# Sums over the states as accumulating transpositions on TensorE, and half of the FFN products on GpSimd

## The chip, the cores and the metric

The kernel runs on one core of a Trainium2 chip. A core has five engines with queues of their own: TensorE (PE; its weight loads are shown as PEld), VectorE (DVE), ScalarE (ACT), GpSimd (POOL) and SyncE (SP, which here only issues DMAs). The metric is the device time of one launch in microseconds, the median of several runs.

## The reference

Two layers of gated cross-attention and feed-forward on x of 4 x 256 tokens of 256 features (1024 tokens), with a context of 4 x 256 x 128. Each result is added to x with the tanh of a gate:

```
x += tanh(g_xattn[0]) * attention(layernorm(x), ctx)       # 128-wide q, k of ctx
x += tanh(g_ffn[0])   * ffn(layernorm(x))                  # ternary weights, silu(gate) * up, rms norm, projection
x += tanh(g_xattn[1]) * ssm(ctx, z=layernorm(x))           # state-space model, 256 channels, 16 states
x += tanh(g_ffn[1])   * moe(layernorm(x))                  # 64 experts, top 8, capacity 128

ssm:  state = state * exp(delta * A) + (delta * u) * B     # for each channel and each of 16 states, along time
      y = sum over states of state * C ;  y = (y + D * u) * silu(z)
ffn:  h = silu(gate) * up ;  out = project(rms_norm(h))    # 1024 hidden features
```

## The kernel before, in words

The stage that the change touches runs from about 73 to 204 us. In it the scans of the state-space model and the FFN of the first layer run side by side.

The scans are 64 steps: 4 phases (two halves of the tokens, two halves of the 256 channels) of 16 states. A step is a 128 channels x 512 tokens tile. For step k, ACT makes the decay `exp(delta*A)` (`decay`, L852, a ring of three tiles `dA`), DVE multiplies du, kept in PSUM bank 5 by `keep_du` (L830) at the start of each phase, by the row of B (L1540) and scans (L1545, a ring of four tiles `hs`). POOL multiplies two steps at a time by C (`product`, L590) into `prod`. PE sums the products of a phase into bank 3, and ACT copies the sum to `y_buf` (`keep_y`, L859). The rows of B and C are spread over the partitions by DMAs of 512 KB that SP issues in a written order: for each pair q, `b_load(q + 3)`, then `c_load(q + 2)` (L439, L445). The second waits until POOL's product q is done, and whatever stands behind it in SP's queue waits too. Every second unit SP also loads the weights of two experts (L451, L453), 590 KB.

A unit f (16 of them) is four steps and one of the sixteen FFN products. PE makes gate and up of the unit (`gate_up`, L1148, 12 matmuls) into banks 7 and 0. ACT makes `silu(gate)` (L890), for which it loads one table and afterwards the one of exp again. Then `h = silu(gate) * up` is made by DVE (`hidden`, L1553) if f is in `ON_DVE`, straight from bank 0, after the four steps of the unit (in the last unit after two); otherwise ACT copies up to SBUF (L892) and POOL multiplies (`pool_hidden`, L603). ACT squares h (`square`, L872); the square of a product made by DVE stands at the end of ACT's own unit, that of one made by POOL in the unit behind, ahead of its silu. POOL adds the squares up (`add_square`, L609), and PE projects h (`project`, L1121) one unit later.

All orders are written out by hand, one queue for each engine, with semaphores. PE's order in unit f is `gate_up(f)`, `project(f-1)`, `sum_late(f-1)`, `sum_early(f)`. In the kernel before POOL adds two of the four products of a unit (`add_pair`, L595), so PE has three sums in a unit, each a matmul with the identity as weights (`sum_state`, L1094, 128x512 f32, which the trace shows as two passes), and in every fourth unit the skip term (L1115).

Behind the scans x2 (x after the first FFN) is normalised and turned (`turn_x2`, L1194), the gates silu(z) are made by ACT (L917), `gated` on DVE multiplies y with them (L1619), and PE makes the router's logits in two halves of the tokens (L1213, L1221) and the new x (`own_part` L1204, `add_y` L1229). DVE's `select` (L1634) finds the top 8 of each token.

Then 64 experts run in rounds of 8, three of each round (`ON_PE`) added by PE with a 0/1 matrix `places`, which DVE makes by comparing `token` with a column of row numbers (`places_of`, L1750); `token` is a row of the numbers of the tokens. For the others POOL issues a scattering DMA (L676), and for all a gathering one (L665).

## Time and profile before

| | |
|---|---|
| median of 3 runs | 419.31 us (418.42 to 420.87) |
| profiled execution, own time | 418.04 us |
| its span, first to last instruction | 416.3 us |
| busy in the span | PE 346.2, DVE 312.0, POOL 280.6, ACT 263.1 us |
| mean clock granted to TensorE | 0.929 of full |

The profile is of one execution. Busy times count the engine's own instructions. A row of the timeline has its start, its duration, the engine, the line of the kernel, the operation, out<-in with shapes, and in brackets the engine's idle time just before it with what ended it. Matmuls overlap: where n of them stand in one row, the distance between starts is (duration - that of one) / (n - 1).

### The profile page before, as it was taken

The page shows a single profiled execution, that of the slowest core. Times are in us where ns is not written, and L with a number is a line of the kernel's source. Part 1 is how long each engine was busy: PE and PEld are TensorE (multiplying, and loading weights), DVE is VectorE, ACT ScalarE, POOL GpSimd, SP SyncE. Part 2 cuts the span into 40 slices and gives each one's busy share as a digit, 9 for nine tenths or more (in the row PEclk, how much of TensorE's full clock was granted, in tenths as well). Part 3 has the DMA queues.
Part 4 walks back from the last instruction along what each step waited for, and adds up shares of the span by engine and source line. Part 5 has one row for each costly group of instructions (what it writes and reads, how often), then busy time and mean ns, then how long its engine had stood idle before and what let it go on. Part 6 is the DMA issues. An engine that isn't in the chain of part 4 may idle for free.

```text
span 416.3 us, 7203 instructions
## 1 busy us (share of the span) xinstructions
PE 346.2 (83%) x2010; PEld 252.7 (61%) x2019; DVE 312.0 (75%) x696; ACT 263.1 (63%) x530; POOL 280.6 (67%) x228
## 2 busy tenths in 40 slices
PE   3945964699789889989985189999999999999990
PEld 2431652255346345545674178889988798998870
DVE  2999899989999999899889946555454535354555
ACT  0899999999978887797274344454445454445410
POOL 4200025699998999999623578878787887877740
PEclk9995895699999999999999579999999999999996
DMA  8930503569999999899101339888988888874567
GB/s 226 374 120 0 158 8 101 189 222 296 276 302 302 286 306 305 283 309 293 68 2 40 107 108 212 222 211 237 217 210 219 206 219 198 218 151 96 88 107 245
DMA packets 63482, 80.52 MB, mean 193 GB/s; under 512 B 7058, under 2 KB 43714, under 8 KB 63458
## 3 DMA queue, kind: packets, MB, share of 16 engines
q1 hardware_dynamic: 53456, 64.43, 49.6%
q0 software_dynamic: 8832, 15.74, 18.7%
q10 hardware_dynamic: 1170, 0.08, 0.3%
q8 instruction: 10, 0.16, 0.2%
q14 instruction: 14, 0.11, 0.1%
HBM read 70.13 MB, written 10.09 MB: 193 GB/s over the span
## 4 chain that ended last, share of the span: by engine, by line
PE 32%; POOL 18%; ACT 14%; DVE 14%; DMA 12%; issue 7%; SPq 2%; DVEq 0%; POOLq 0%; ACTq 0%
PE bank L1303 10%; POOL ssm L590 9%; PE bank L1341 8%; PE bank L1296 5%; DMA ssm<-routed,idx 5%; PE bank L1283 3%; DMA arena<-in_L_ffn_w_gate_up 3%; DVE bank L1540 2%; DVE ssm L1545 2%; POOL ffn L609 2%; POOL sums L676 2%; POOL ssm L595 2%; DMA ssm<-bc_rows 2%; DMA du<-sums 2%; ACT ssm L751 1%
## 5 line engine op out<-in xcount | busy, mean ns | idle before, releaser
L665 POOL DMA_INDIRECT ssm<-routed,idx x64 | 66.0, 1031 | 21.8 <-issue 13.7
L1545 DVE TENSOR_TENSOR_SCAN ssm<-ssm,bank 128x512 f32<-128x512 f32 x64 | 78.1, 1221 | 3.3 <-issue 1.0
L590 POOL TENSOR_TENSOR ssm<-ssm,bc_buf 128x1024 f32<-128x1024 f32 x31 | 73.0, 2356 | 7.3 <-DVE ssm L1545 3.4
L676 POOL DMA_INDIRECT sums<-ssm,idx x40 | 67.1, 1677 | 13.4 <-issue 9.8
L1770 DVE SCALAR_TENSOR_TENSOR ssm<-ssm,bank 128x96 f32<-128x96 f32 x64 | 20.0, 312 | 73.7 <-ACT ssm L964 73.6
L1303 PE MATMUL bank<-ssm,wguT 128*128 128x256 bf16 x576 | 72.4, 272 | 0.0
L1303 PEld LDWEIGHTS bank<-ssm,wguT 128*128 128x128 bf16 x576 | 56.1, 97 | 11.9 <-DVE ssm L1762 0.3
L964 ACT ACTIVATE ssm<-bank 128x96 f32<-128x96 f32 x64 | 16.0, 250 | 73.8 <-PE bank L1341 73.8
L1094 PE MATMUL bank<-ssm,ident 128*128 128x512 f32 x98 | 48.2, 605 | 8.1 <-POOL ssm L590 5.0
L1341 PE MATMUL bank<-arena,ssm 128*128 (+1 forms) x256 | 53.3, 331 | 1.6 <-ACT ssm L947 1.1
L1148 PE MATMUL bank<-xs,wguT 128*128 128x512 bf16 x185 | 45.2, 393 | 5.3 <-POOL xs L574 4.6
L852 ACT ACTIVATE ssm<-delta,A_sb 128x510 f32<-128x510 f32 x64 | 43.8, 713 | 7.3 <-DVE ssm L1545 7.1
L554 POOL TENSOR_SCALAR rstd<-mv 128x4 f32<-128x4 f32 x8 | 2.3, 288 | 63.6 <-DVE mv L1404 51.6
L1341 PEld LDWEIGHTS bank<-arena,ssm 128*128 128x128 f32 x256 | 40.9, 193 | 3.6 <-issue 2.2
L1148 PEld LDWEIGHTS bank<-xs,wguT 128*128 128x128 bf16 x192 | 19.0, 100 | 34.0 <-issue 12.6
L1296 PE MATMUL bank<-arena,ssm 96*128 (+1 forms) x128 | 39.1, 387 | 0.5 <-ACT ssm L951 0.5
L1094 PEld LDWEIGHTS bank<-ssm,ident 128*128 128x128 f32 x98 | 17.6, 190 | 27.9 <-POOL ssm L590 10.9
L1283 PE MATMUL bank<-ident,ssm 128*128 128x128 f32 x128 | 26.0, 285 | 7.1 <-DMA ssm<-routed,idx 7.1
L947 ACT ACTIVATE ssm<-bank 128x256 f32<-128x256 f32 x64 | 24.5, 383 | 11.2 <-PE bank L1283 11.2
L1540 DVE TENSOR_TENSOR bank<-bank,ssm 128x512 f32<-128x512 f32 x44 | 29.9, 680 | 1.6 <-ACT bank L830 1.1
L957 ACT ACTIVATE ssm<-bank 128x256 f32<-128x256 f32 x64 | 24.5, 383 | 6.9 <-PE bank L1296 4.0
L1283 PEld LDWEIGHTS bank<-ident,ssm 128*128 128x128 f32 x128 | 22.8, 198 | 8.4 <-DMA ssm<-routed,idx 8.3
(227 smaller groups left out, 685.3 us busy)
## 6 DMA issues: line engine op xcount, KB each, us to landing
bc_buf<-bc_rows SPq DMA_DIRECT2D x32, 512.0 KB, 4.5
ssm<-bc_rows SPq DMA_DIRECT2D x22, 512.0 KB, 5.4
arena<-in_L_ffn_gate_proj SPq DMA_DIRECT2D x32, 192.0 KB
arena<-in_L_ffn_up_proj SPq DMA_DIRECT2D x32, 192.0 KB
arena<-in_L_ffn_down_proj SPq DMA_DIRECT2D x32, 192.0 KB
B_last<-bc_rows SPq DMA_DIRECT2D x10, 512.0 KB, 5.5
sums<-zero_f SPq DMA_DIRECT2D x1, 2304.0 KB, 14.0
arena<-in_L_ffn_w_gate_up SPq DMA_DIRECT2D x1, 2048.0 KB, 11.5
```

The source lines that it names most:

```text
L590: pool.tensor_tensor(prod[:, a:b, :], hs[:, a:b, :], C_buf[:, a:b, :], ALU.mult).then_inc(s.prod_ok, 1)
L665: pool.indirect_dma_start(out=xe[:, k, :], out_offset=None, in_=routed, in_offset=bass.IndirectOffsetOnAxis(ap=idx2[:, k, 0:1], axis=0)).t ...
L676: pool.indirect_dma_start(out=sums, out_offset=bass.IndirectOffsetOnAxis(ap=idx2[:, k, 1:2], axis=0), in_=ye[:, k, :], in_offset=None, com ...
L852: act.activation(part(dA[:, k % 3, 0:1], (L, 2), (1, L - 1), offset=1), part(delta[:, h, 0:1], (L, 2), (1, L - 1), offset=th * 512 + 1), A ...
L1094: pe.matmul(bank[3][:, :], ident[:, :], prod[:, a, :], start=first, stop=False, skip_group_check=True).then_inc(s.sum_ok, 1)
L1148: ins = pe.matmul(bank[(7, 0)[g]][:, :], wguT[:, kc, hc * P + g * H:hc * P + g * H + P], xs[:, part3, kc, th * 512:th * 512 + 512], start= ...
L1283: ins = pe.transpose(of_input()[:, t * P:t * P + P], part(xe[:, k, 0:1], (2, P), offset=t), ident[:, :])
L1296: pe.matmul(of_result(), hhT[0:I, k % 2, :], w_dn[:, bass.ds(slot, 1), :], start=True, stop=True).then_inc(s.m_y_ps, 1)
L1303: ins = pe.matmul(bank[4 + j // 2][:, (j % 2) * D:(j % 2) * D + D], places[:, which, j, :], ye_parts[:, which, c, :], start=False, stop=Fa ...
L1341: ins = pe.matmul(bank[1][:, 0:2 * I], xeT[:, k % 2, t * P:t * P + P], w_gu[:, :, bass.ds(slot, 1), t * I:(t + 1) * I], start=t == 0, stop ...
L1540: dve.tensor_tensor(x[:, :], bank[5][:, :], B_buf[q % 3][:, k % 2, :], ALU.mult).then_inc(s.dBu_ok, 1)
L1545: dve.tensor_tensor_scan(hs[:, k % 4, :], dA[:, k % 3, :], x[:, :], 0.0, ALU.mult, ALU.add).then_inc(s.scan_ok, 1)
```

## The change

The four products of a unit are summed on PE without POOL's pair sums. Each product is transposed into bank 3 in four pieces of 128 x 128 (`matmul` with `is_transpose`, the product as weights, the identity moving), accumulating, so that bank 3 and `y_buf` hold y with time on the partitions; the skip term is made in the same layout. Behind the scans `turn_y` turns y back on PE into banks 0, 3, 6 and 7, and `gated` reads it there. `add_pair` and its semaphore are gone. `ON_DVE` holds the odd units, so POOL makes the products of units 0, 2, ..., 14. `mean_over_deviation(3, 1)` moves ahead of the second `gated`. `token` becomes a row of 16-bit floats.

```diff
@@ -54,7 +54,7 @@
 PHASES = 4
 STEPS = PHASES * DS
 UNITS = STEPS // 4
-ON_DVE = tuple(f for f in range(UNITS) if f % 4)
+ON_DVE = tuple(f for f in range(UNITS) if f % 2)
 PAIRS = STEPS // 2
 
 
@@ -119,7 +119,7 @@
         self.xs_rest = sem("xs_rest")
         self.xs_lo = sem("xs_lo")
         self.scan_ok = sem("scan_ok")
-        self.pair_ok = sem("pair_ok")
+        self.y_turned = sem("y_turned")
         self.last_ok = sem("last_ok")
         self.hsq_ok = sem("hsq_ok")
         self.ss_sb = sem("ss_sb")
@@ -344,7 +344,7 @@
         hhT = part(ssm_flat, (P, 2), (1, P), offset=4096)
         ye = part(ssm_flat, (D, NX), (1, D), offset=4608)
         idx2 = sb("idx2", [P, NX, 2], I32)
-        token = part(xin[:, 0, 0, 0:1], (1, TOK))
+        token = part(xin[:, 0, 0, 0:1], (1, TOK // 2)).bitcast(F16)
         places = part(wguT[:, 0, 0:1], (1, 3 * TOK)).rearrange("p (b j m) -> p b j m", b=3, m=P)
         ye_parts = part(ssm_flat, (1, 9 * D // 2), offset=6656).bitcast(BF16).rearrange("p (b c d) -> p b c d", b=3, d=D)
         ye_rest = part(ssm_flat, (1, D), offset=7808)
@@ -368,6 +368,10 @@
         def of_result():
 
             return bank[3][:, 0:D]
+
+        def y_of(c, h):
+
+            return bank[((0, 3), (6, 7))[c][h]][:, :]
 
         def x3_of(j):
 
@@ -582,17 +586,9 @@
                 pool.wait_ge(s.scan_ok, 2 * q + 2)
                 a, b = 2 * (q % 2), 2 * (q % 2) + 2
                 f = q // 2
-                if q % 2 == 1 and f > 0:
-                    pool.wait_ge(s.sum_ok, 3 * f)
-                elif f > 0:
-                    pool.wait_ge(s.pair_ok, f)
-                    pool.wait_ge(s.sum_ok, 3 * f - 2)
+                if f > 0:
+                    pool.wait_ge(s.sum_ok, 4 * f - 2 + 2 * (q % 2))
                 pool.tensor_tensor(prod[:, a:b, :], hs[:, a:b, :], C_buf[:, a:b, :], ALU.mult).then_inc(s.prod_ok, 1)
-
-            def add_pair(f):
-
-                pool.wait_ge(s.prod_ok, 2 * f + 2)
-                pool.tensor_tensor(prod[:, 2, :], prod[:, 2, :], prod[:, 0, :], ALU.add).then_inc(s.pair_ok, 1)
 
             def pool_hidden(f):
 
@@ -626,7 +622,6 @@
                 product(2 * f + 1)
                 if f == 0:
                     pool_hidden(0)
-                add_pair(f)
             add_square(UNITS - 2)
             add_square(UNITS - 1)
             product(PAIRS - 2)
@@ -855,7 +850,7 @@
 
             def keep_y(p):
 
-                act.wait_ge(s.sum_ok, 12 * (p + 1) + (1 if p == 3 else 0))
+                act.wait_ge(s.sum_ok, DS * (p + 1))
                 act.activation(y_buf[:, p % 2, (p // 2) * 512:(p // 2) * 512 + 512], bank[3][:, :], ACT.Copy).then_inc(s.y_sb, 1)
 
             def keep_projection():
@@ -1088,31 +1083,35 @@
                     ins = pe.transpose(dst[:, c, :], pv[:, k, c * P:c * P + P], ident_b[:, :])
                 ins.then_inc(s.quantT_ps, 1)
 
-            def sum_state(f, a, ready, count, first=False):
-
-                pe.wait_ge(ready, count)
-                pe.matmul(bank[3][:, :], ident[:, :], prod[:, a, :], start=first, stop=False, skip_group_check=True).then_inc(s.sum_ok, 1)
+            def sum_state(a, first=False):
+
+                for t in range(4):
+                    ins = pe.matmul(bank[3][:, t * P:t * P + P], prod[:, a, t * P:t * P + P], ident[:, :], start=first and t == 0, stop=False,
+                                    is_transpose=True, skip_group_check=True)
+                ins.then_inc(s.sum_ok, 1)
 
             def sum_early(f):
 
                 if f % 4 == 0 and f > 0:
                     pe.wait_ge(s.y_sb, f // 4)
-                sum_state(f, 1, s.prod_ok, 2 * f + 1, first=f % 4 == 0)
+                pe.wait_ge(s.prod_ok, 2 * f + 1)
+                sum_state(0, first=f % 4 == 0)
+                sum_state(1)
 
             def sum_late(f):
 
                 if f < UNITS - 1:
-                    sum_state(f, 3, s.prod_ok, 2 * f + 2)
-                    sum_state(f, 2, s.pair_ok, f + 1)
+                    pe.wait_ge(s.prod_ok, 2 * f + 2)
                 else:
-                    sum_state(f, 0, s.prod_ok, 2 * f + 1)
-                    sum_state(f, 2, s.last_ok, 1)
-                    sum_state(f, 3, s.last_ok, 1)
+                    pe.wait_ge(s.last_ok, 1)
+                sum_state(2)
+                sum_state(3)
                 if f % 4 == 1:
                     p = f // 4
                     pe.wait_ge(s.skip_ok, 2)
-                    t = slice((p // 2) * 512, (p // 2) * 512 + 512)
-                    pe.matmul(bank[3][:, :], skip_diag[:, p % 2, :], u[:, p % 2, t], start=False, stop=False, skip_group_check=True)
+                    for t in range(4):
+                        a = (p // 2) * 512 + t * P
+                        pe.matmul(bank[3][:, t * P:t * P + P], u[:, p % 2, a:a + P], skip_diag[:, p % 2, :], start=False, stop=False, skip_group_check=True)
 
             def project(f):
 
@@ -1237,10 +1236,21 @@
                         ins = pe.matmul(bank[7][:, j * E:j * E + E], (tri if i == j else ones_b)[:, :], mask_b[:, i, :], start=i == 0, stop=i == j)
                 ins.then_inc(s.pos_ps, 1)
 
+            def turn_y(c):
+
+                pe.wait_ge(s.y_sb, 4)
+                pe.wait_ge(s.xn4T_sb, 4 * c)
+                for h in halves:
+                    for t in range(4):
+                        ins = pe.transpose(y_of(c, h)[:, t * P:t * P + P], y_buf[:, h, c * 512 + t * P:c * 512 + t * P + P], ident[:, :])
+                    ins.then_inc(s.y_turned, 1)
+
             turn_x2(0)
+            turn_y(0)
             logits_of_x2(0)
             turn_x2(1)
             own_part(0)
+            turn_y(1)
             logits_of_y(0)
             add_y(0)
             logits_of_x2(1)
@@ -1597,7 +1607,7 @@
 
             dve.wait_ge(ld_C[1], 16 * (PAIRS // 2))
             dve.wait_ge(s.scan_ok, STEPS)
-            dve.wait_ge(s.sum_ok, 3 * (UNITS - 1))
+            dve.wait_ge(s.sum_ok, 4 * (UNITS - 1))
             dve.tensor_tensor(prod[:, 2:4, :], hs[:, 2:4, :], C_buf[:, 2:4, :], ALU.mult).then_inc(s.last_ok, 1)
             mean_squares(1, bank[7])
             coefficient(0, 2)
@@ -1613,14 +1623,14 @@
             dve.tensor_copy(d_eh[:, :], d_e[:, :]).then_inc(s.diag_ok, 1)
             def gated(c, h):
 
-                dve.wait_ge(s.y_sb, 2 * c + 2)
+                dve.wait_ge(s.y_turned, 2 * c + h + 1)
                 dve.wait_ge(s.z_sb, 4 * c + 2 * h + 2)
                 c2 = slice(c * 512, c * 512 + 512)
-                dve.scalar_tensor_tensor(out=u[:, h, c2], in0=y_buf[:, h, c2], scalar=tg[:, 1:2], in1=xnT[:, h, c2], op0=ALU.mult, op1=ALU.mult).then_inc(s.y2_sb, 1)
+                dve.scalar_tensor_tensor(out=u[:, h, c2], in0=y_of(c, h), scalar=tg[:, 1:2], in1=xnT[:, h, c2], op0=ALU.mult, op1=ALU.mult).then_inc(s.y2_sb, 1)
 
             gated(0, 0)
+            mean_over_deviation(3, 1)
             gated(0, 1)
-            mean_over_deviation(3, 1)
             gated(1, 0)
             gated(1, 1)
 
```

## Rows read from the trace of the kernel before

**Rows 1.** Windows, the scan: length, busy us (instructions) by engine, clock, DMA share, GB/s

```profile
73.46:203.87 130.41, 119.05 (x434) 64.00 (x442) 124.09 (x142) 110.63 (x145) 120.97 (x71) 0.97 0.85 274
```

**Rows 2.** Timeline of DVE, units 4 to 6 and the start of 7

```profile
105.88 0.69 DVE L1540 TENSOR_TENSOR bank<-bank,B_last 128x512 f32<-128x512 f32 x1
...
113.28 0.68 DVE L1540 TENSOR_TENSOR bank<-bank,ssm 128x512 f32<-128x512 f32 x1
...
117.74 0.70 DVE L1540 TENSOR_TENSOR bank<-bank,B_last 128x512 f32<-128x512 f32 x1 [0.68 <-DMA B_last<-bc_rows]
...
122.03 0.69 DVE L1540 TENSOR_TENSOR bank<-bank,ssm 128x512 f32<-128x512 f32 x1
...
130.01 0.69 DVE L1540 TENSOR_TENSOR bank<-bank,B_last 128x512 f32<-128x512 f32 x1
```

**Rows 3.** Timeline of DVE, the waits for ACT

```profile
171.47 0.70 DVE L1540 TENSOR_TENSOR bank<-bank,ssm 128x512 f32<-128x512 f32 x1 [1.11 <-ACT bank L830]
...
199.46 0.69 DVE L1553 TENSOR_TENSOR xin<-ffn,bank 128x512 f32<-128x512 f32 x1 [0.85 <-ACT ffn L890]
```

**Rows 4.** Timeline of POOL, the second product of unit 4

```profile
115.60 2.36 POOL L590 TENSOR_TENSOR ssm<-ssm,bc_buf 128x1024 f32<-128x1024 f32 x1
```

**Rows 5.** Lines on POOL, whole trace: count, ns min/median/max, first and last start, shapes

```profile
L595 POOL TENSOR_TENSOR ssm<-ssm x15: 1263/1268/1277, 84.6 to 197.6; 128x512 f32<-128x512 f32 x15
...
L609 POOL TENSOR_TENSOR ffn<-ffn x16: 1261/1272/1283, 88.5 to 200.9; 128x512 f32<-128x512 f32 x16
```

**Rows 6.** Timeline of PE: projection, two sums, FFN products, and transpositions of the turn

```profile
141.43 1.89 PE L1121 MATMUL bank<-wpT,xin 128*128 128x256 f32 x8
143.15 1.88 PE L1094 MATMUL bank<-ssm,ident 128*128 128x512 f32 x4
...
146.99 2.75 PE L1148 MATMUL bank<-xs,wguT 128*128 128x512 bf16 x12
...
212.84 1.04 PE L1204 MATMUL bank<-ident,ssm 128*128 128x128 f32 x8
```

**Rows 7.** Timeline of ACT, unit 3, the copy of du

```profile
105.06 0.58 ACT L830 ACTIVATE bank<-du 128x512 f32<-128x512 f32 x1
```

**Rows 8.** Timeline of the turn behind the scan: PE, ACT, DVE

```profile
210.13 2.00 PE L1213 MATMUL bank<-router_sb,ssm 128*128 128x64 f32 x16 [1.04 <-DVE x_res L1583]
...
212.95 1.05 ACT L911 ACTIVATE ssm<-bank 128x512 f32<-128x512 f32 x2
...
214.58 2.00 PE L1221 MATMUL bank<-router_sb,u 128*128 128x64 f32 x16 [0.70 <-DVE u L1619]
...
221.27 0.59 DVE L1634 MAX8 top<-bank 128x8 f32<-128x64 f32 x4
```

**Rows 9.** Groups by line and form: busy us, mean ns, idle before

```profile
L665 POOL DMA_INDIRECT ssm<-routed,idx x61 | 62.8, 1030 | 18.6 <-issue 13.1 <-DVE idx L1804 4.6 <-ACT ssm L957 0.9
...
L1750 DVE TENSOR_SCALAR wguT<-xin,fix 128x1024 bf16<-128x1024 f32 x24 | 18.7, 778 | 0.4
...
L1699 DVE TENSOR_SCALAR u<-du 128x384 f16<-128x384 f16 x8 | 1.8, 288 | 0.0
```

**Rows 10.** Timeline of DVE and of POOL in a round of experts

```profile
340.53 0.75 DVE L1750 TENSOR_SCALAR wguT<-xin,fix 128x1024 bf16<-128x1024 f32 x1
...
340.76 1.34 POOL L665 DMA_INDIRECT ssm<-routed,idx  x1 [0.30 <-issue]
```

**Rows 11.** Waits, 240 to 400 us: us in total, times, longest

```profile
PE bank L1283 <- DMA ssm<-routed,idx: 2.6, 4, 1.0
```

**Rows 12.** Windows, 20 us in the middle of the scan

```profile
130.00:150.00 20.00, 17.67 (x65) 8.67 (x64) 19.28 (x23) 17.77 (x25) 18.40 (x11) 1.00 0.98 311
```

**Rows 13.** Timeline of PE ahead of the scan

```profile
41.33 1.97 PE L1051 MATMUL bank<-ident,wguT 128*128 128x128 f32 x16
43.22 3.73 PE L1057 MATMUL bank<-wpT,dtT 8*128 8x512 f32 x8
```

**Rows 14.** Windows, 2 us ahead of the scan

```profile
46.00:48.00 2.00, 2.00 (x6) 1.02 (x5) 2.00 (x1) 2.00 (x5) 0.00 (x0) 0.69 0.50 181
```

## The prediction

> **What bounds the kernel now.** I read the 40 slices first: the change touches the scan over states and the turn to the experts behind it. Of the scan the windows give busy times: over 130.41 us DVE is busy 124.09, POOL 120.97, PE 119.05, ACT 110.63 [rows 1]. Three engines at over 90%: a share alone does not say which one paces. So I read DVE's timeline. One unit of four states in which POOL makes the FFN product runs on DVE from 105.88 to 113.28, 7.40 us; one in which DVE makes it from 122.03 to 130.01, 7.98 us [rows 2]. Four and twelve of them make 125.4 us, so the waits between are 5.0 us. Those that the timeline names are not for POOL: they are for a load of B (0.68), for ACT's copy of du (1.11) and for ACT's silu ahead of the last product (0.85) [rows 2, 3]. The other 2.4 us are at the start of the stage and in smaller gaps, some of them again for B. DVE is therefore the pace of the scan, with POOL close behind.
>
> How close: the last scan of unit 4 ended when DVE began the next unit at 113.28, but POOL began the product of those states at 115.60 [rows 2, 4]. POOL runs 2.3 us behind, and SP issues the next C load, and behind it in its queue the next B load, only when that product is done. So POOL's lag reaches DVE through the load queue.
>
> **The change, part by part.** The sums are made against the profiled execution, 418.04 us (span 416.30 and 1.74 around it); that is 1.27 below the median of 419.31, and I carry the difference over to the median.
>
> DVE loses the product in units 2, 6, 10 and 14: 4 x (7.98 - 7.40) = -2.3 us. It is on the path.
>
> POOL loses 15 pair sums of 1.268 and gains four products of the shape of L609, 1.272 [rows 5]: -19.0 + 5.1 = -13.9 us. Per unit: two products of 2.36 [rows 4] and one squares sum make 5.99, with the hidden product 7.26, mean 6.6, where it is now 7.26 and 8.53, mean 7.6. By itself this gains nothing, since DVE does not wait for POOL; it removes the lag, and loads are issued up to 2 us sooner. The waits for B then mostly go, 0.68 and a part of the smaller gaps: bounds 0 and -1.3, I take -0.9, as the lag is three times the wait but the loads also queue on the DMA engines.
>
> PE: the projection at 141.43 is shown as 1.89 us and the sums behind it start after 1.72, so a group ends with a tail of about 0.17 that overlaps the next. Without it a unit has 12 FFN products in 2.6, the projection in 1.7, and three sums of two passes each, four passes taking 1.71, 2.6: 6.9 in all [rows 6]. A 128x128 f32 transposition into an accumulating bank is on record: eight of L1204 in 1.04, so 0.11 each [rows 6]. Four states of four make 16 x 0.11 = 1.8 us, and the unit 6.1 against DVE's 7.7. The skip term, four matmuls of 128 columns for one of 512, streams the same columns; nothing. PE's relief is off the path. Had the transpositions no overlap, each would take its tail too, 0.28, and 16 of them 4.5: a rival below.
>
> ACT gets four more copies of `up` (as large as the copy of du in L830, 0.58 [rows 7]) in units 2, 6, 10 and 14, and the square of an even unit moves ahead of the silu of the odd unit behind it. The even case is what units 4, 8 and 12 do now, and the unit from 105.88 has no wait in it [rows 2]. The odd case costs: in unit 3 ACT's copy of du ends at 105.06 + 0.58 = 105.64 [rows 7], and DVE wants it at 105.88; a square of the same size ahead makes it 0.3 late. The same in unit 7 (less) and 11. Unit 11's present wait of 1.11 comes from PE arriving late there, and PE gets 0.8 us a unit back. Bounds -1.1 and +1.2; I take -0.4. The last product (DVE, unit 15) already waits 0.85 for the silu; square(14) goes ahead of it: +0.6, at least 0.
>
> Added waits: POOL's product waits for PE's sums of the unit before (behind it stand POOL's squares and products; PE finishes them about 2 us before POOL gets there). DVE's last product waits for the same and finds it done.
>
> Scan: -2.3 - 0.9 - 0.4 + 0.6 = -3.0, bounds -4.7 (all waits gone, no new one) and -0.5 (loads and copies take the gain back).
>
> The turn behind the scan. PE gets 16 transpositions more to turn y back. The first eight fit into PE's wait of 1.04 for x2 [rows 8]. The second eight wait for ACT's L911, which ends at 212.95 + 1.05 = 214.0, and take 0.9, so the logits that began at 214.58 begin at 214.9: +0.3, behind which stand all of PE's later logits, for which DVE's second select at 221.27 waits [rows 8]. On DVE a small operation moves one place forward, which lets ACT's gates start 0.5 sooner; the select behind the logits gives it back. Bounds -0.5 and +0.4; I take 0.
>
> The experts. `token` becomes f16, so the 24 comparisons L1750 (0.778 us, 18.7 in all) read 16 instead of 32 bits [rows 9]. The nearest f16 row is L1699, 0.288 us for 384 elements [rows 9], so the new time lies between that and 0.75; I take the middle, 0.5, 6 us less on DVE. DVE has time there. But L1750 holds up POOL: a gather issued inside it took 1.34 us [rows 10] where the mean of its line is 1.03 [rows 9]. PE waits 2.6 us in all for gathers that land late [rows 11]; that bounds the gain. I take -0.8, ends 0 and -2.6.
>
> The Trainium skill (SBUF — State Buffer, Who interferes with whom) says that DVE in a two-port mode shuts GpSimd out, descriptor writing included; the gather's 1.34 agrees. Its VectorE: DVE Perf Modes (The perf-mode tier table) gives a `tensor_scalar` 693 ns in bf16 and 1227 in f32 at 2048 elements; by that ratio, an estimate, L1750 would go to 0.44, and the sum would be the same within 0.1.
>
> Sum: -3.0 + 0 - 0.8 = -3.8. Profiled 414.2; on the median 415.5. The ends: -4.7 - 0.5 - 2.6 = -7.8, 411.5; and -0.5 + 0.4 + 0 = -0.1, 419.2.
>
> **Rivals.**
> *The loads pace.* Two units need eight loads of 524 KB (128 partitions x 1024 x 4 bytes) and 590 KB of expert weights (two experts of three 256 x 96 x 4), 4.78 MB. Now that takes (3 x 7.98 + 7.40)/2 = 15.7 us; the forecast wants 15.4, or 311 GB/s. The queue at its fullest moved 311 GB/s at a share of 0.98 [rows 12]. If 15.4 cannot be had, DVE's 0.3 a pair turns into waits for B, and only the experts' part and a little remain: 418.3. For: the share. Against: over the whole scan the share is 0.85 [rows 1].
>
> *All slack comes through.* POOL's lag is behind every wait of the loads, PE's relief takes unit 11's, and the experts stop waiting for gathers: 412.5.
>
> *PE becomes the bound (slower).* Its place is the scan; it decides once a unit of PE exceeds 7.7 us, that is, (7.7 - 4.3)/16 = 0.21 us a transposition. Unoverlapped, at 0.28, a unit is 8.8, the scan 141, +10 us: 429. Against: L1204 runs at 0.11 [rows 6].
>
> *PE's clock falls (slower).* The sums are now matmuls and become transpositions, and the stretch between PE's projections and its next FFN products holds only these and waiting. At 1.2 GHz a unit is 12.2 us; if half of PE's work ran so, 9.2 a unit, 146 us, +16: 431 or so. It decides from 7.7 us, a quarter of the work. For: after a run of transpositions and of products with 8 rows (L1051, L1057) [rows 13] the clock fell to 1.2 GHz, a mean of 0.69 of full, in a stretch in which PE counts as busy all the time [rows 14]. Against: it stood at 2.4 GHz in the middle of the scan [rows 12], where PE also waits (11 us over the stage [rows 1]); and while it is slow PE has no gap between its FFN products and projections.
> The Trainium skill (TensorE: Matmul & The Clock Gate, Part 4: PE-mode transpose) says that transposition does not count as busy the way a matmul does. By that rule the clock would fall in some units; the rows neither prove nor exclude it, and I give this rival the larger part of the slower chance.
>
> **How the numbers follow.** Forecast 0.56 (own range 413.5 to 417.4), loads pace 0.19, all slack 0.15, PE by transpositions 0.03, by its clock 0.07. Half a per cent, 2.1 us, is what a measurement can tell from no change. Faster (under 417.2): nearly all of the forecast, all of the slack case, a little of the loads' case, 0.73. Slower (over 421.4): the two PE cases, with little else, 0.09. Same 0.18. The range takes the ends of the sum, 411.5 to 419.2: outside remain the slow cases and a few per cent below.
>
> **What would show it.** Right: units of 7.4 and 8.0 alternate on DVE; L1094's place is taken by x4 groups of about 0.6 us with 0.11 between starts; POOL idles over 0.5 us a unit; L1750 near 0.5; PEclk 1.00 over the scan; a wait of 1.5 ahead of L1553 in the last unit. Wrong: DVE waiting for B in most units (loads), for silu in most units or PEclk under 1.00 (PE), or a second select later than in the profile before by over 0.5 us relative to the scan's end.

## The result, and the profile after

The changed kernel took 417.1 us (median of 19 runs, 415.35 to 419.83 and one of 421.98), the kernel before beside it on the same chip 419.16 (19 runs); the ratio is 0.9952, with a 95% interval of 0.9934 to 0.9971. It is faster by 2.0 us, about half of the 3.8 forecast.

The profiled execution of the changed kernel was one of its longer ones: 419.13 us with a span of 417.4. A second profile of the same kernel, A0 below, fell on a short one, 415.44. So the kernel spreads over some 4 us, and what its median holds is not read from one profile alone.

The window of the scan, columns as in [rows 1], whose answer this is:

```profile
73.51:206.99 133.48, 111.30 (x616) 78.31 (x616) 121.71 (x138) 112.53 (x149) 107.14 (x60) 0.94 0.85 267
```

DVE has 2.4 us less work and POOL 13.8 less, as forecast, PE 7.8 less, and yet the stage is 3.1 us longer. What DVE waits for has changed. Its timeline, to be held against [rows 2, 3]:

```profile
102.50 1.22 DVE L1555 TENSOR_TENSOR_SCAN ssm<-ssm,bank 128x512 f32<-128x512 f32 x1 [0.57 <-POOL ssm L591]
...
114.04 0.70 DVE L1550 TENSOR_TENSOR bank<-bank,ssm 128x512 f32<-128x512 f32 x1 [0.50 <-DMA ssm<-bc_rows]
...
119.25 0.70 DVE L1550 TENSOR_TENSOR bank<-bank,B_last 128x512 f32<-128x512 f32 x1 [1.40 <-DMA B_last<-bc_rows]
...
135.60 0.70 DVE L1550 TENSOR_TENSOR bank<-bank,ssm 128x512 f32<-128x512 f32 x1 [0.88 <-DMA ssm<-bc_rows]
...
152.52 0.70 DVE L1550 TENSOR_TENSOR bank<-bank,ssm 128x512 f32<-128x512 f32 x1 [1.42 <-DMA ssm<-bc_rows]
...
167.10 1.22 DVE L1555 TENSOR_TENSOR_SCAN ssm<-ssm,bank 128x512 f32<-128x512 f32 x1 [1.94 <-issue]
...
174.67 0.70 DVE L1550 TENSOR_TENSOR bank<-bank,ssm 128x512 f32<-128x512 f32 x1 [0.23 <-ACT bank L825]
...
202.59 0.69 DVE L1563 TENSOR_TENSOR xin<-ffn,bank 128x512 f32<-128x512 f32 x1 [1.38 <-ACT ffn L885]
```

Four waits for a row of B make 4.2 us. In the waits from 84 to 235 us (us in total, times, longest) the loads stand first, and those of C stand on POOL:

```profile
POOL ssm L591 <- DMA bc_buf<-bc_rows: 15.7, 10, 3.0
...
PE bank L1089 <- POOL ssm L591: 13.5, 9, 3.0
...
DVE bank L1550 <- DMA ssm<-bc_rows: 2.8, 3, 1.4
...
DVE bank L1550 <- DMA B_last<-bc_rows: 1.4, 1, 1.4
```

Before, the same view had 1.2 us of POOL waiting for C and 1.0 of DVE waiting for B:

```profile
POOL ssm L590 <- DMA bc_buf<-bc_rows: 1.2, 1, 1.2
...
DVE bank L1540 <- DMA B_last<-bc_rows: 0.7, 1, 0.7
...
DVE bank L1540 <- DMA ssm<-bc_rows: 0.3, 1, 0.3
```

How one such wait comes about, in the timelines of SP's queue and of POOL:

```profile
109.19 0.47 SPq L455 DMA_DIRECT2D arena<-in_L_ffn_gate_proj  x1
...
110.78 0.40 SPq L443 DMA_DIRECT2D B_last<-bc_rows  x1
112.37 0.86 SPq L449 DMA_DIRECT2D bc_buf<-bc_rows  x1
```

```profile
109.99 2.36 POOL L591 TENSOR_TENSOR ssm<-ssm,bc_buf 128x1024 f32<-128x1024 f32 x1 [1.23 <-DMA bc_buf<-bc_rows]
...
120.59 2.35 POOL L591 TENSOR_TENSOR ssm<-ssm,bc_buf 128x1024 f32<-128x1024 f32 x1 [2.14 <-DMA bc_buf<-bc_rows]
```

POOL's product ends at 112.35, SP issues the load of C into the tile that it freed at 112.37, and POOL gets it at 120.59, 8.2 us later. Ahead of it in the queue stand three loads of expert weights and one of B, which DVE gets at 119.25, 8.5 us after its issue. The DMA engines are full there: from 108 to 121 us their share is 1.01 at 302 GB/s. C has two tiles, so a tile goes through product, issue and load once in each unit. Here that is 2.4 + 8.2 = 10.6 us, where DVE could do a unit in 7.4 or 8.0; with the median load of C in the scan from 84 us on, 5.0, it is 7.4, which leaves nothing over. Before, POOL came to its products later, behind the pair sums, and found the load there.

### The profile page after: what moved, and what is told of

It reads as the page before. It is cut to its first block, busy times and chain, and to the rows that moved or that the text cites. A ratio compares the mean times of both kernels' runs of the same rounds, so it can differ in the third digit from the quotient of the medians.

```text
span 417.4 us, 7584 instructions
## 1 busy us (share of the span) xinstructions
PE 340.2 (82%) x2217; PEld 270.8 (65%) x2217; DVE 305.0 (73%) x692; ACT 265.0 (63%) x534; POOL 265.3 (64%) x217
## 4 chain that ended last, share of the span: by engine, by line
PE 46%; ACT 18%; DVE 14%; DMA 8%; issue 8%; POOL 4%; SPq 1%; DVEq 0%; POOLq 0%; ACTq 0%
PE bank L1313 13%; PE bank L1351 10%; PE bank L1306 6%; PE bank L1293 3%; ACT ssm L847 3%; DVE bank L1550 3%; DVE ssm L1555 3%; ACT L847 2%; POOL ssm L591 2%; DMA ssm<-bc_rows 2%; DMA B_last<-bc_rows 2%; ACT L885 2%; DMA ssm<-routed,idx 2%; PE bank L1147 2%; PE bank L1299 2%
## 5 line engine op out<-in xcount | busy, mean ns | idle before, releaser
L591 POOL TENSOR_TENSOR ssm<-ssm,bc_buf 128x1024 f32<-128x1024 f32 x31 | 73.2, 2360 | 25.1 <-DMA bc_buf<-bc_rows 15.7
L660 POOL DMA_INDIRECT ssm<-routed,idx x64 | 65.0, 1015 | 21.8 <-issue 14.3
L671 POOL DMA_INDIRECT sums<-ssm,idx x40 | 65.6, 1640 | 14.2 <-issue 10.1
L1147 PE MATMUL bank<-xs,wguT 128*128 128x512 bf16 x192 | 47.2, 398 | 6.2 <-POOL xs L578 4.2
L1089 PE MATMUL bank<-ident,ssm 128*128 128x128 f32 x256 | 36.8, 293 | 18.2 <-POOL ssm L591 13.5
L1089 PEld LDWEIGHTS bank<-ident,ssm 128*128 128x128 f32 x256 | 31.5, 151 | 23.3 <-POOL ssm L591 13.8
L1293 PE MATMUL bank<-ident,ssm 128*128 128x128 f32 x128 | 25.8, 284 | 5.6 <-DMA ssm<-routed,idx 5.6
L1293 PEld LDWEIGHTS bank<-ident,ssm 128*128 128x128 f32 x128 | 22.9, 198 | 6.3 <-DMA ssm<-routed,idx 6.2
```

What stands on the lines that cost most here:

```text
L591: pool.tensor_tensor(prod[:, a:b, :], hs[:, a:b, :], C_buf[:, a:b, :], ALU.mult).then_inc(s.prod_ok, 1)
L660: pool.indirect_dma_start(out=xe[:, k, :], out_offset=None, in_=routed, in_offset=bass.IndirectOffsetOnAxis(ap=idx2[:, k, 0:1], axis=0)).t ...
L671: pool.indirect_dma_start(out=sums, out_offset=bass.IndirectOffsetOnAxis(ap=idx2[:, k, 1:2], axis=0), in_=ye[:, k, :], in_offset=None, com ...
L1089: ins = pe.matmul(bank[3][:, t * P:t * P + P], prod[:, a, t * P:t * P + P], ident[:, :], start=first and t == 0, stop=False, is_transpose= ...
L1147: ins = pe.matmul(bank[(7, 0)[g]][:, :], wguT[:, kc, hc * P + g * H:hc * P + g * H + P], xs[:, part3, kc, th * 512:th * 512 + 512], start= ...
L1293: ins = pe.transpose(of_input()[:, t * P:t * P + P], part(xe[:, k, 0:1], (2, P), offset=t), ident[:, :])
```

## The experiments

All were timed in five rounds against the kernel before. "Scan" is from the first scan's start to the last one's end on DVE in the run's profile, "rest" from the last `select` to the end of the span; the two columns of waits are those of the scan. They ran in three groups, in which the kernel before took 419.91 (A0, E4, E5, E6), 419.16 (E1, E3, E10, E9) and 419.0 us (E2, E6b, E11, E8), so ratios are to be compared.

| | kernel | median | ratio (95%) | scan | rest | POOL waits for C | DVE waits for B |
|---|---|---|---|---|---|---|---|
| | before | 419.16 | 1 | 129.6 | 194.7 | 1.2 | 1.0 |
| | changed | 417.1 | 0.9952 (0.9934 to 0.9971) | 132.8 | 192.5 | 15.7 | 4.2 |
| A0 | changed, again | 418.98 | 0.9979 (0.9944 to 1.0014) | 127.7 | 193.2 | 15.6 | 1.3 |
| E4 | changed, weights behind the scan | 414.67 | 0.9898 (0.9864 to 0.9932) | 126.7 | 192.1 | 4.6 | 0 |
| E5 | before, weights behind the scan | 417.78 | 0.9954 (0.9930 to 0.9977) | 128.6 | 195.2 | 0 | 0 |
| E6 | changed, three tiles for C | 415.12 | 0.9900 (0.9871 to 0.9929) | 128.0 | 192.8 | 0 | 1.2 |
| E1 | before, f16 `token` | 416.87 | 0.9928 (0.9897 to 0.9958) | 129.3 | 192.7 | 0.9 | 0.5 |
| E2 | changed, f32 `token` | 419.32 | 1.0001 (0.9969 to 1.0033) | 128.5 | 194.7 | 13.9 | 2.5 |
| E3 | changed, 12 products on DVE | 414.89 | 0.9907 (0.9868 to 0.9945) | 129.1 | 193.4 | 17.7 | 1.8 |
| E10 | changed, zeros ahead of the sums | 416.95 | 0.9953 (0.9917 to 0.9989) | 131.0 | 191.7 | 13.3 | 2.5 |
| E9 | sums as matmuls | 420.82 | 1.0028 (0.9997 to 1.0058) | 133.8 | 192.3 | 6.3 | 0 |
| E6b | E4 and E6 together | 414.39 | 0.9874 (0.9841 to 0.9908) | 126.7 | 193.0 | 0 | 0 |
| E11 | E6b, 12 products on DVE | 413.09 | 0.9861 (0.9819 to 0.9902) | 127.1 | 192.6 | 0 | 0 |
| E8 | E6b, squares later | 421.03 | 1.0044 (1.0016 to 1.0072) | 132.6 | 193.4 | 0 | 0 |

**A0, the changed kernel unchanged, for its spread.**

> The changed kernel itself, for a second profile beside its parts: ratio 0.995 as measured. Theory 1 (the loads pace: without the pair sum POOL reaches the next product before its C load has landed, and B loads queue behind): the scan, from the first to the last scan on DVE, is again 130 us or more, with POOL waiting over 10 us for C loads and DVE over 2 us for B loads. Theory 2 (PE: transpositions let the clock fall and the silu comes late): stretches at 1.2 GHz within the scan again, and DVE's waits follow them. Theory 3 (the profiled execution was an unlucky one): the scan takes about 127 us, as predicted.

Its twelve runs went from 415.41 to 421.06, where E5, with no late load, stayed within 417.0 to 419.1, and E6b within 413.3 to 414.7. The profile has a scan of 127.7 us where that of the first had 132.8, with the same 15.6 us of POOL waiting for C but 1.3, not 4.2, of DVE waiting for B. So POOL's waits for C cost DVE little by themselves; what DVE feels are the rows of B that come late behind them. A kernel whose loads land just in time or just late is one with a wide spread.

**E1 and E2, the f16 row alone and the rest alone.** E1 is the kernel before with the one new line; E2 is the changed kernel with the old one:

```diff
-        token = part(xin[:, 0, 0, 0:1], (1, TOK))
+        token = part(xin[:, 0, 0, 0:1], (1, TOK // 2)).bitcast(F16)
```

> The kernel before with the token row as f16 and nothing else. If the shorter comparisons are what shortens the experts (from the last select to the end 194.7 us before, 192.1 to 193.2 in the changed kernel's profiles), the time falls by 1.5 to 2.5 us, to 0.994 to 0.9965. By the prediction's term it would fall by 0.8 (0.998). If the experts' gain comes from another edit, nothing (1.000).

> The changed kernel with the token row as f32 again: the scan, the turn and the POOL and DVE edits without the shorter comparisons. If the f16 row is the whole gain (alone it measured 0.993), this is level with the kernel before or slower, 1.000 to 1.004. By the prediction's sum, in which the scan carries 3.0 of 3.8 us, it would be 0.993.

The row alone is worth -3.0 us (0.9928), and all the rest of the change nothing (1.0001). The two intervals are each some 1.3 us to a side; in the profiles the rest of the span is 191.7 to 193.4 us in each kernel with the f16 row and 194.7 or 195.2 in the three without, so about 2 us of the gain are the experts' and the scan's part of the median is near 0. The comparison itself, its line in the changed kernel and in E2 (min/median/max in ns):

```profile
L1760 DVE TENSOR_SCALAR wguT<-xin,fix x24: 475/481/822, 251.4 to 400.3; 128x1024 bf16<-128x1024 f16 x24
```

```profile
L1760 DVE TENSOR_SCALAR wguT<-xin,fix x24: 743/748/1090, 248.1 to 399.5; 128x1024 bf16<-128x1024 f32 x24
```

And POOL's two lines of indirect DMAs, the gathers and the scatters, again changed and E2 (count | busy us, mean ns):

```profile
L671 POOL DMA_INDIRECT sums<-ssm,idx x40 | 65.6, 1640 | 14.2 <-issue 10.1 <-ACT ssm L952 3.7 <-DMA sums<-ssm,idx 0.4
L660 POOL DMA_INDIRECT ssm<-routed,idx x64 | 65.0, 1015 | 21.8 <-issue 14.3 <-DVE idx L1814 3.4 <-DVE idx L1734 2.6
```

```profile
L660 POOL DMA_INDIRECT ssm<-routed,idx x64 | 67.3, 1052 | 21.8 <-issue 14.6 <-DVE idx L1814 3.0 <-DVE idx L1734 2.6
L671 POOL DMA_INDIRECT sums<-ssm,idx x40 | 66.1, 1652 | 13.8 <-issue 9.7 <-ACT ssm L952 3.6 <-DMA sums<-ssm,idx 0.4
```

With shorter comparisons POOL spends 2.8 us less on issuing (65.0 + 65.6 against 67.3 + 66.1), and the stage is 2.2 us shorter (192.5 against 194.7). PE's waits for late gathers between the rounds, which the prediction took as the bound of the gain, went with them (245 to 400 us: us in total, times, longest; E2, then changed):

```profile
PE bank L1293 <- DMA ssm<-routed,idx: 3.4, 3, 1.4
```

```profile
PE bank L1293 <- DMA ssm<-routed,idx: 1.1, 1, 1.1
```

That is 2.3 us, so the path of the 2.2 is likely the shorter comparison, the shorter issue of a gather, and PE's wait for it; no run took away POOL's 2.8 us by themselves.

**E4, E5, E6 and E6b, the loads out of the way.** In E4 (changed kernel) and E5 (kernel before) SP issues the weights of the first experts only when all rows of B and C are issued:

```diff
-                if f % 2 == 0 and f < PRE:
-                    sp.wait_ge(s.quantT_ps, 6)
-                    moe_load((f // 2) % 2, f)
                 for q in (2 * f, 2 * f + 1):
...
+            sp.wait_ge(s.quantT_ps, 6)
+            for f in range(0, PRE, 2):
+                moe_load((f // 2) % 2, f)
```

In E6 the weights stay, and C has three tiles, the third in room that is free in this stage, so that each load is issued one product earlier; E6b has both.

```diff
-                if q >= 2:
-                    sp.wait_ge(s.prod_ok, q - 1)
-                sp.dma_start(C_buf[:, 2 * (q % 2):2 * (q % 2) + 2, :], rows(q, 0)).then_inc(ld_C[q % 2], 16)
+                if q >= 3:
+                    sp.wait_ge(s.prod_ok, q - 2)
+                sp.dma_start(C_buf[q % 3], rows(q, 0)).then_inc(ld_C[q % 3], 16)
...
-                    if q + 2 < PAIRS:
-                        c_load(q + 2)
+                    if q + 3 < PAIRS:
+                        c_load(q + 3)
```

> The changed kernel with the eight loads of expert weights of the scan issued behind all loads of B and C, into the turn, where the DMA engines are nearly idle. Theory 1: the loads of the scan fall by 4.7 MB of some 36; waits for B vanish, POOL's for C shrink to a few us, the scan goes to 126 to 127 us, and the time falls 3 to 5 us below the changed kernel, to 412 to 414 (ratio 0.984 to 0.988). Theory 2: the time stays within 1 us of the changed kernel. If experts wait for their late weights, the stage behind is longer by what the loads stick out.

> The kernel before with the same loads moved. Theory 1: before the change POOL's pair sum covered most of the C loads, so here only the waits for B of 1 to 1.3 us go: 417.8 to 418.3 (ratio 0.996 to 0.998); the difference between this and the changed kernel with moved loads is the price of POOL and DVE alone, 3 us or more. Theory 2: no change (1.000).

> The changed kernel with three buffers for C instead of two (the third lies in a tile that is free by then), so that a C load is issued one product earlier; the bytes are the same. Theory 1, by the latency of the C ring: POOL's waits for C vanish, the time falls by 2 to 4 us to 413 to 415. Theory 1, by the rate of the DMA engines: the waits move from C to B and the time falls by less than 1 us. Theory 2: no change.

> The changed kernel with three C buffers and the expert weights behind the scan's loads, both at once. If loads are what stands between DVE and its own pace, the waits of DVE for B and of POOL for C are gone, the scan goes to 126 us or below, and the time to 411.5 to 414 (0.982 to 0.988). If the clock or ACT holds it, no better than either alone (0.990).

Against A0, which ran beside them, E4 and E6 are 4.3 and 3.9 us shorter (against the first measurement, 0.9952, by 2.3 and 2.2); the kernel before gains 1.9 by the same move of the weights (0.9954). A0's profiled execution was a short one, with a scan as long as E6's. What E6 takes away are the long ones: none of its six runs is over 416.8, where nine of A0's twelve are. Either edit alone takes away most of what the loads cost, so a want of bytes is not the main cause: E6 moves what the changed kernel moves, at 273 GB/s over the scan, in 128.0 us, with 1.2 us of waits for B left. It is mainly the place of a load in the queue and the time of its issue. In E6b no wait for a load is left, and all of DVE's waits of 0.2 us and more between the stage's start and its end are these:

```profile
85.60 1.22 DVE L1555 TENSOR_TENSOR_SCAN ssm<-ssm,bank 128x512 f32<-128x512 f32 x1 [1.24 <-issue]
...
103.40 1.22 DVE L1555 TENSOR_TENSOR_SCAN ssm<-ssm,bank 128x512 f32<-128x512 f32 x1 [0.55 <-POOL ssm L591]
...
106.96 0.69 DVE L1550 TENSOR_TENSOR bank<-bank,B_last 128x512 f32<-128x512 f32 x1
...
122.32 0.69 DVE L1550 TENSOR_TENSOR bank<-bank,ssm 128x512 f32<-128x512 f32 x1
...
138.00 0.70 DVE L1550 TENSOR_TENSOR bank<-bank,ssm 128x512 f32<-128x512 f32 x1 [0.23 <-ACT bank L825]
...
162.02 1.22 DVE L1555 TENSOR_TENSOR_SCAN ssm<-ssm,bank 128x512 f32<-128x512 f32 x1 [0.31 <-DVE bank L1550]
...
197.50 0.69 DVE L1563 TENSOR_TENSOR xin<-ffn,bank 128x512 f32<-128x512 f32 x1 [1.37 <-ACT ffn L885]
```

Two units without a wait take 15.36 us (106.96 to 122.32), where the forecast's 7.40 + 7.98 make 15.38. The scan is 126.7, the forecast's 129.6 - 3.0 = 126.6, but not by the forecast's terms, as E11 shows.

**E3 and E11, twelve products back on DVE,** in the changed kernel and in E6b:

```diff
-ON_DVE = tuple(f for f in range(UNITS) if f % 2)
+ON_DVE = tuple(f for f in range(UNITS) if f % 4)
```

> The changed kernel with ON_DVE as before, so that DVE makes twelve of the sixteen FFN products again. Theory 1 (loads pace the scan): DVE's 2.3 us more fill waits that are there anyway, and the time stays within 1 us of the changed kernel (0.995 to 0.999), with fewer waits of DVE for B. DVE as the pace: 2.3 us more, 419 to 420 (1.000 to 1.002).

> As the one with three C buffers and the weights behind, but with DVE making twelve products as before the change. With the loads out of the way the term of DVE's relief should show: this one 1.5 to 2.5 us slower than with eight (scan 128 against 126). If eight products on DVE are no gain even then, the two are level within 1 us.

If the relief of DVE were worth its 2.3 us, both would be 2.3 slower than with eight. E3 is not slower (0.9907 against 0.9952 and 0.9979), nor is E11 (0.9861 against 0.9874); both pairs overlap. With the loads out of the way the timelines can be added up. Of E11, DVE's waits, and its units:

```profile
84.58 1.22 DVE L1555 TENSOR_TENSOR_SCAN ssm<-ssm,bank 128x512 f32<-128x512 f32 x1 [1.23 <-issue]
...
106.01 0.69 DVE L1550 TENSOR_TENSOR bank<-bank,B_last 128x512 f32<-128x512 f32 x1
...
113.42 0.67 DVE L1550 TENSOR_TENSOR bank<-bank,ssm 128x512 f32<-128x512 f32 x1
...
121.38 0.69 DVE L1550 TENSOR_TENSOR bank<-bank,ssm 128x512 f32<-128x512 f32 x1
...
196.91 0.69 DVE L1563 TENSOR_TENSOR xin<-ffn,bank 128x512 f32<-128x512 f32 x1 [0.85 <-PE bank L1120]
```

Units of 7.41 and 7.96, twelve long and four short, and two waits that make 2.1 us; E6b has eight and eight and 3.9 us of waits, one of 0.16 included. Of the 2.2 us by which DVE is busy for less time in E6b's scan, 1.8 come back as waits for POOL, for ACT's copy and silu, and for DVE's own product with B, and the scans differ by 0.4, 127.1 against 126.7.

Held against E5, where DVE has the same work and no load is late either, E11's scan is 1.5 us shorter, 127.1 against 128.6. What is gone is, in the main, this wait of E5:

```profile
170.06 0.70 DVE L1540 TENSOR_TENSOR bank<-bank,ssm 128x512 f32<-128x512 f32 x1 [1.22 <-ACT bank L830]
```

So from the kernel before to E6b the scan loses 1.0 by the loads (E5), 1.5 by the new sums and 0.4 by DVE's relief, one profile each. The medians are coarser: E11 is 3.9 us below E5 by their ratios, 0.9861 and 0.9954, and the f16 row has 2 to 3 of that. E11 is the fastest version of all, 6 us below the kernel before, though not shown to be faster than E6b.

**E9, the sums as matmuls again,** four a unit without pair sums (the kernel before, with the f16 row and eight products on DVE):

```diff
-                    sum_state(f, 3, s.prod_ok, 2 * f + 2)
-                    sum_state(f, 2, s.pair_ok, f + 1)
+                    sum_state(f, 2, s.prod_ok, 2 * f + 2)
+                    sum_state(f, 3, s.prod_ok, 2 * f + 2)
```

> The kernel before with f16 tokens, odd ON_DVE and no pair sums, but the four sums of a unit as matmuls with the identity, 3.4 us a unit of PE instead of 1.8 by transposition; y is kept as before. PE's unit is 2.6 + 1.7 + 3.4 = 7.8 us, a little over DVE's 7.7. If PE's time matters, the scan is 2 to 5 us longer than the changed kernel's, 418 to 422 (0.998 to 1.007). If the loads pace and the clock's falls cost something, it is level with the changed kernel or up to 1 us below it, with the clock at 2.4 GHz all through.

1.0028: a pair sum left out by POOL is a matmul of two passes more for PE, and PE is then the engine that is late: in the scan ACT waits for its gate and up 11.5 us, 3.4 in the changed kernel.

```profile
ACT ffn L886 <- PE bank L1144: 11.5, 9, 2.3
```

So the transpositions are what lets the pair sums go. With them instead of matmuls the kernel is 0.5 to 0.8% shorter.

**E10, TensorE's clock.** Four matmuls with a tile of zeros, which add nothing to the sums, stand ahead of the wait for POOL's first product in twelve units:

```diff
+                if f % 4:
+                    for t in range(4):
+                        pe.matmul(bank[3][:, :], zeros_b[:, 0:P], zeros_b[:, :], start=False, stop=False, skip_group_check=True)
                 pe.wait_ge(s.prod_ok, 2 * f + 1)
```

> The changed kernel with four matmuls of zeros (128 x 512 bf16, 0.22 us each) added to bank 3 ahead of PE's wait for the early product in twelve of the sixteen units; the sums are the same. Theory 2 (the clock's falls cost the time): fewer or no stretches at 1.2 GHz within the scan, and 1 to 3 us less than the changed kernel (0.988 to 0.993). Theory 1 (loads): the clock stays up and the time stays within 1 us, or is a little longer.

The falls of the clock in the scan went from two to one, and the time is the changed kernel's, 0.9953 against 0.9952. One fall more or less is also what two executions of the same kernel differ by: A0 has three, with a scan 5 us shorter than that of the first profile. What the falls look like, in windows of 2 us of the changed kernel (columns as in [rows 1]):

```profile
120.00:122.00 2.00, 0.01 (x1) 0.00 (x0) 1.97 (x3) 1.93 (x3) 1.41 (x1) 1.00 0.93 321
122.00:124.00 2.00, 1.00 (x5) 1.00 (x6) 2.00 (x3) 0.34 (x1) 2.00 (x2) 0.61 0.48 166
124.00:126.00 2.00, 2.00 (x9) 1.19 (x8) 1.97 (x3) 1.38 (x3) 2.00 (x2) 0.53 0.90 322
126.00:128.00 2.00, 2.00 (x11) 1.03 (x10) 1.93 (x4) 1.53 (x2) 1.03 (x2) 1.00 0.69 243
```

PE has nothing to do from 120 to 122 us, since POOL waits for C. When the sums come it works at 1.2 GHz, 0.61 and 0.53 of full in the two windows, and is back at 2.4 GHz from 126. Before, it stood at 2.4 GHz in the middle of the scan [rows 12]. DVE is idle for 0.07 us at most in any of these windows.

A fall needs no late load. E11, in which nothing waits for one, has two; the first follows a wait of PE for ACT, which copies the sums of a phase out of bank 3:

```profile
145.01 1.09 PE L1089 MATMUL bank<-ident,ssm 128*128 128x128 f32 x8 [2.09 <-ACT bc_buf L854]
...
146.15 4.22 PE L1147 MATMUL bank<-xs,wguT 128*128 128x512 bf16 x11
```

The FFN products, 2.75 for twelve at 2.4 GHz [rows 6], take 4.22 for the eleven in the trace, and DVE has no wait behind them. The second fall of the changed kernel's first profile, from 156.6 to 160.0, is another matter. It lies on the way to the wait of 1.94 at 167.10, for which DVE's timeline names only "issue":

```profile
153.93 2.36 POOL L591 TENSOR_TENSOR ssm<-ssm,bc_buf 128x1024 f32<-128x1024 f32 x1 [1.25 <-DMA bc_buf<-bc_rows]
...
156.34 1.77 PE L1089 MATMUL bank<-ident,ssm 128*128 128x128 f32 x8 [1.23 <-POOL ssm L591]
...
158.75 2.51 PE L1120 MATMUL bank<-wpT,ffn 128*128 128x256 f32 x8
...
163.89 0.60 ACT L885 ACTIVATE ffn<-bank 128x512 f32<-128x512 f32 x1 [2.81 <-PE bank L1147]
...
166.29 1.95 ACT L847 ACTIVATE ssm<-delta,A_sb 128x510 f32<-128x510 f32 x3
```

POOL's product is late for C, PE's transpositions wait for it and take 1.77 where they take 1.04 at full clock, the projection takes 2.51 for 1.89, and ACT waits 2.81 us for its gate. Behind the silu ACT loads a table, and the first decay after that, at 166.29, is the one that the scan at 167.10 waits for. By these rows some 1.3 of the 1.94 us are the clock's (0.73 + 0.62, an estimate); the rest is not split. So a fall can pass without a wait of DVE, and one cost it over a microsecond. E10 shows no price in the median, but it is a weak test, since its matmuls of zeros also take PE's time.

**E8, squares later.** In E6b, ACT's square of a product made by POOL goes behind the silu of the next unit, to take the 0.5 us in front of the last product away:

```diff
-                if f > 0 and f - 1 not in ON_DVE:
-                    square(f - 1)
+                if f > 0 and f - 1 not in ON_DVE:
+                    act.wait_ge(s.h_ok, f)
                 act.wait_ge(s.gu_ps, f + 1)
...
+                if f > 0 and f - 1 not in ON_DVE:
+                    square(f - 1)
```

> Three C buffers, the weights behind, and ACT's square of a product of POOL moved behind the silu of the next unit. The last product on DVE then waits 0.8 instead of 1.4 us for its silu and the copy of du is not late: 0.5 to 1 us below the one without the move, 0.981 to 0.986, if DVE's own waits are all that is left.

A miss, 6.6 us slower than E6b. The waits show the way it took:

```profile
POOL ffn L605 <- ACT ffn L867: 21.9, 8, 4.6
...
DVE ssm L1557 <- POOL ssm L591: 6.4, 6, 1.8
```

POOL's sum of squares stands ahead of its products of states in the written order. It now waits 21.9 us for the later square, the products behind it are late, and DVE finds the tile of a state not yet free. I had asked what stands behind the moved instruction on ACT and not what stands behind the one that waits for it on POOL.

## Why the prediction was right and where it was not

The kernel is faster, as forecast, by half of it. Of the three parts of the sum the turn's zero held, the other two were mis-sized, in opposite ways, and that they nearly cancel is luck.

*DVE's relief, -2.3: right as work, wrong as time.* The long and the short units alternate as forecast, and DVE's busy time fell by 2.4. But units that are shorter run into their partners: E6b and E11 leave 0.4. The prediction added the relief to the sum and priced only the one wait that it had found (silu, +0.6, measured 1.38 - 0.85 = +0.5).

*Loads, -0.9: wrong in sign.* This is the step that failed: "it removes the lag, and loads are issued up to 2 us sooner. The waits for B then mostly go". The waits for C on POOL went from 1.2 to 15.7 us, those for B from 1.0 to 4.2 (1.3 in A0). POOL's lag had been cover for the load of C. Without it POOL's next product waits for a load that is issued only when the one two before it is done, so SP cannot run ahead, and the rows of B, which DVE needs, stand behind in the same queue. This is the rival "The loads pace", which I gave 0.19, argued from bandwidth (a pair of units would need 311 GB/s). The runs show it, but by another way than the rival's: E6 moves the same bytes without most of the loss. What it left, the experts' part and little more, is what the runs have: 418.3 by this rival and 415.5 by the forecast, 417.1 measured.

*ACT's copy of du, -0.4:* the wait of 1.11 in unit 11 [rows 3] is 0.23 now; -0.9, within the bounds.

*PE's transpositions:* right. The first eight sums of a unit, on PE's timeline, against L1204 in [rows 6]:

```profile
110.53 1.04 PE L1089 MATMUL bank<-ident,ssm 128*128 128x128 f32 x8
```

That is 0.11 from one to the next also where they accumulate, so the rival that PE becomes the bound by them falls; with matmuls, in E9, PE is the late engine and the scan takes 133.8.

*PE's clock:* "PEclk 1.00 over the scan" was wrong, and the price of 16 us far too high: two falls of 3.4 us, three in A0, not half of PE's work. The Trainium skill (TensorE: Matmul & The Clock Gate, Part 4: PE-mode transpose) says that transposition does not count as busy as a matmul does; the trace agrees in so far as the clock fell in the scan of the changed kernel and its variants with transpositions, and not once after the scan's first 8 us in the kernel before, E5, E1 and E9, whose sums are matmuls. That does not show the transpositions to be the cause by themselves: in those four PE is then never idle for over 1.5 us at a stretch, and in each of the others it is, for 1.9 us or more, at least twice. No run separates the two. What the rows add is that the clock was back while the next FFN products or projections ran.

*The turn, 0:* right. From the end of the last scan to the start of the last `select` it takes 17.9 us, before 17.8.

*Experts, -0.8:* the size of the comparison was right (0.48 at the median, forecast 0.5; the other estimate, 0.44, would by the same share have made the term -1.0 and not the same within 0.1); the gain is about 2, in the upper part of the bounds of 0 and -2.6. I had taken a third of the bound and given no reason for the third. It was the term that made the result.

*Why the sum came near all the same:* the scan was forecast at -3.0 and gave about 0 in the median, and the experts gave some 1.2 to 2.2 more than forecast. The scan of E6b, 126.7 for a forecast of 126.6, is a coincidence of the same kind: -1.0, -1.5 and -0.4, where the forecast had -0.9 for the loads, +0.2 for ACT's copy and silu, and -2.3 for the relief.

What stays open: why one execution loses 1.3 us to late rows of B and another 4.2; whether the clock falls for the transpositions or for PE's idle stretches; and whether E11 is faster than E6b.

## What to carry to other kernels

An engine that runs late may be the cover of a transfer: before its work is cut, work out the round of the buffer behind it (work on it, issue, load with what stands ahead in the queue) and hold that against the new pace, and give the ring a tile more or move what stands ahead in the same change. When an engine is spared work, recompute who is late next at the new pace, and give the relief to the sum only up to the next waiter's distance; here 0.4 of 2.3 us were left. A one-line edit in a stage where another engine bounds the time can be worth more than the large change beside it: time each part alone.

## What the runs showed of the hardware

- Transpositions of 128x128 f32 that accumulate in a bank follow each other at 0.11 us at 2.4 GHz, as ones that write it afresh do. A whole state of 128x512 takes 0.44, where a matmul of two passes took 0.86 (1.71 for four passes, [rows 6]). In a stretch at 1.2 GHz eight of the transpositions took 1.77, where they take 1.04 at 2.4.
- A comparison of 1024 elements with a value per partition took 0.48 us from f16 and 0.75 from f32, both into bf16, and POOL's indirect DMAs beside it got shorter, 1052 to 1015 ns for a gather.
- A load of 512 KB of C on a full queue landed a median 5.0 us after its issue in the scan from 84 us on (4.5 before), one of B or C up to 8.8; the mean rate of the stage, 267 GB/s after and 274 before, does not show it.
